# The last linear stage done per row block inside the attention loop, with keys and values split in place

## The diff under test

`phase4` is gone. Row block m is finished inside the attention loop while the next row block is computed: statistics at the end of its first unit, normalised rows at the end of the second, four transposes behind the scores of the third (`y_turn`), the product behind the scores of the fourth (`y_product`); both use `psT`, the bank that the query transposes use. Only the last row block is finished after the loop. The transposes of the attention's own rows (`x_turn`) move from ahead of the scores to behind them, and their low half (`x_low`) moves behind the row maxima. The matrix is loaded in the first batch and transposed and split in its fifth to seventh unit. Keys and values of the next batch are loaded per group onto the place of the low halves (`k_next` over `k_lo`, `v_next` over `v_lo`), behind the last use of that group, and split there. The output is stored straight from `x_out`.

```diff
+    b_xln, gbias = sb("b_xln", [P, E]), sb("b_gbias", [P, E])
+    bT_lo, bT_hi = (sb(n, [P, EC, P], F32R) for n in ("b_xT_lo", "b_xT_hi"))
+    k_in = nc.alloc_sbuf_tensor_at("k_in", [P, NKV, S], F32, offset=room[0] - 4 * E * 4)
...
     k_hi, k_lo = (sb(n, [P, NKV, S], F32R) for n in ("k_hi", "k_lo"))
+    k_next = nc.alloc_sbuf_tensor_at("k_next", [P, NKV, S], F32, offset=room[0] - NKV * S * 4)
     v_hi, v_lo = (sb(n, [P, TPB, NKV, HD], F32R) for n in ("v_hi", "v_lo"))
+    v_next = nc.alloc_sbuf_tensor_at("v_next", [P, TPB, NKV, HD], F32, offset=room[0] - NKV * S * 4)
...
+    W_TURNS_IN_T = 0
+    W_TURNS = {4: (0, 1), 5: (2,), 6: (3,)}
...
+    def finished(b, k, first):
+
+        return None if first and k < NKV else tile_of(b, k) - 1
...
# SyncE
+        def load_k(b, g):
+
+            sp.wait_ge(s["s_mm"], 2 * (U * (b - 1) + NKV + g + 1))
...
+        def load_v(b, g):
+
+            sp.wait_ge(s["o_mm"], U * (b - 1) + NKV + g + 1)
...
+        def turn_b(b, last):
+            if not last:
+                load_x(2 * b + 2, 0)
+            store(2 * b - 2, 0)
+            load_residual(2 * b, 0)
+            if not last:
+                load_x(2 * b + 3, 1)
+                load_k(b + 1, 0)
+            store(2 * b - 1, 1)
+            load_residual(2 * b + 1, 1)
+            if not last:
+                pieces(b + 1)
...
# VectorE
+        def between(b, k, last, first):
+            m, p = finished(b, k, first), 1 - k // NKV
+            n3 = ahead(b, k, 3, last)
+            if n3 and n3[1] % NKV == 0:
+                x_low(tile_of(*n3))
+            if first:
+                for c in W_TURNS.get(k, ()):
+                    last_low(c)
+            if m is not None and k % NKV == 2:
+                y_low(m)
+            if m is not None and k % NKV == 3:
+                y_finish(m, p)
...
             p_low(u)
-            if n3 and n3[1] % NKV == 0:
-                x_low(tile_of(*n3))
             if n2:
                 q_stats(u + 2, k % 2)
             if n1:
                 row_max(u + 1, (k + 1) % 2)
+            between(b, k, last, first)
+            if n1:
                 normalise(u + 1)
...
+            if m is not None and k % NKV == 0:
+                y_statistics(m, p)
+            if m is not None and k % NKV == 1:
+                y_normalised(m, p)
...
# GpSimd
+            if mt is not None and k % NKV == 0:
+                y_norm(mt)
+            if mt is not None and k % NKV == 1:
+                y_bias(mt, p)
...
# ScalarE, ahead of the exponentials
+            if m is not None and k % NKV == 2:
+                y_high(m)
...
# TensorE
+        def y_turn(m, q_before):
+            pe.wait_ge(s["b_xln"], m + 1)
+            pe.wait_ge(s["q_lo"], q_before)
+            for c in range(EC):
+                mm = pe.transpose(psT[:, c * P:(c + 1) * P], b_xln[:, c * P:(c + 1) * P], core.ident[:])
+            mm.then_inc(s["b_tr"], 1)
+
+        def y_product(m, q_before):
+            pe.wait_ge(s["b_xlo"], m + 1)
+            pe.wait_ge(s["q_lo"], q_before)
+            if isinstance(m, int) and m == 0:
+                pe.wait_ge(s["b_wlo"], EC)
+            three(psT[:], [((bT_hi[:, c, :], bT_lo[:, c, :]), (b_hi[:, c, :], b_lo[:, c, :])) for c in range(EC)]).then_inc(s["b_mm"], 1)
...
             p_turn(u)
+            if n1:
+                scores(u + 1, n1[0], n1[1] % NKV)
             if n3 and n3[1] % NKV == 0:
                 x_turn(tile_of(*n3), u + 2)
-            if n1:
-                scores(u + 1, n1[0], n1[1] % NKV)
+            if first:
+                for c in W_TURNS.get(k, ()):
+                    w_turn(c, u)
+            if m is not None and k % NKV == 2:
+                y_turn(m, turned)
+            if m is not None and k % NKV == 3:
+                y_product(m, turned)
...
             if n2:
+                if first and k in W_TURNS:
+                    pe.wait_ge(s["b_wlo"], W_TURNS[k][-1] + 1)
+                if m is not None and k % NKV == 2:
+                    pe.wait_ge(s["b_xlo"], m + 1)
+                if m is not None and k % NKV == 3:
+                    pe.wait_ge(s["b_out"], m + 1)
                 q_turn(u + 2, tile_of(*(n3 or n2)) + 1)
...
             unit(B - 1, k, True)
         out_project(U * B - 1, NT - 1, NKV - 1)
+        y_turn(NT - 1, U * B)
+        pe.wait_ge(s["b_out"], NT - 1)
+        y_product(NT - 1, U * B)
```

More of the change, by code:

```diff
@@ L1580, in attention_stage, with w_bank @@
     psQ, psT, psS, psP, psO, psY = core.bank[0], core.bank[1], core.bank[2:4], core.bank[4:6], core.bank[6], core.bank[7]
+    W_TURNS_IN_T = 0
+    W_TURNS = {4: (0, 1), 5: (2,), 6: (3,)}
+    def w_bank(c):
+        return psT if c == W_TURNS_IN_T else psQ
     names = ("wo_in0 wo_in1 w_hi w_lo x_in res_in kv_in x_out bn nmax fence veps rstd xln x_tr x_hi x_lo kv_hi kv_lo q_mm q_raw q_sq q_me q_rs q_scale q_tr q_hi q_lo "
-             "s_mm nbias exp rden norm_dve norm_pool p_tr p_hi p_lo o_mm o_hi o_lo g_mm y fence_dve").split()
+             "s_mm nbias exp rden norm_dve norm_pool p_tr p_hi p_lo o_mm o_hi o_lo g_mm y fence_dve "
+             "kv_next0 kv_next1 kv_next2 kv_next3 b_win b_gb b_wtr b_whi b_wlo b_bn b_veps b_rstd b_xln b_sum b_tr b_xhi b_xlo b_mm b_out").split()
     s = {n: core.sem("p3_" + n) for n in names}
@@ L1595, in weight_part, with w_part, k_and_v @@
         return src, wo_hi[:, GH * g:GH * (g + 1), :], wo_lo[:, GH * g:GH * (g + 1), :]
+    def w_part(w, c):
+        return w[:].rearrange("p i (q c) -> p i q c", c=EC)[:, :, :, c]
+    def finished(b, k, first):
+        return None if first and k < NKV else tile_of(b, k) - 1
+    def k_and_v(b, g):
+        if isinstance(b, int) and b == 0:
+            return k_in[:, g, :], v_in[:, :, g, :]
+        return k_next[:, g, :], v_next[:, :, g, :]
     def ahead(b, k, d, last):
@@ L1636, in sync_part @@
         load_x(0, 0)
-        load_kv(0)
+        load_kv_first()
         load_x(1, 1)
@@ L1644, in sync_part, with pieces @@
         load_residual(1, 1)
[L1646 to L1653, removed]
+        sp.wait_ge(s["kv_lo"], 2 * NKV)
+        sp.dma_start(b_wsum[:], core.wsum_d.rearrange("p (c n) -> p c n", c=EC)).then_inc(s["b_win"], 16)
+        load_x(2, 0)
+        load_x(3, 1)
+        sp.wait_ge(s["b_wtr"], 2)
+        sp.dma_start(gbias[:], core.gb_d.rearrange("(a n) -> a n", a=1).to_broadcast([P, E])).then_inc(s["b_gb"], 16)
+        def pieces(b):
+            for g in range(NKV):
+                load_v(b, g)
+                if g + 1 < NKV:
+                    load_k(b, g + 1)
+        def turn_b(b, last):
[10 more added lines that the diff above has]
+                pieces(b + 1)
+        load_k(1, 0)
+        pieces(1)
         with sp.Fori(1, B - 1) as b:
-            turn_b(b)
+            turn_b(b, False)
+        turn_b(B - 1, True)
         store(NT - 2, 0)
@@ L1736, in residual, with y_statistics, y_normalised, y_low @@
                                      op0=ALU.mult, op1=ALU.add).then_inc(s["y"], 1)
+        def y_statistics(m, p):
+            dve.wait_ge(s["y"], m + 1)
+            fence(dve, s["fence_dve"])
+            dve.bn_stats(b_stats[:], x_out[:, p, :]).then_inc(s["b_bn"], 1)
+            dve.wait_ge(s["b_bn"], 2 * m + 1)
+            fence(dve, s["fence_dve"])
+            dve.bn_aggr(b_mv, b_stats[:]).then_inc(s["b_bn"], 1)
+            dve.wait_ge(s["b_bn"], 2 * m + 2)
+            dve.tensor_scalar(b_veps, b_mv[:, 1:2], LN_EPS, None, ALU.add).then_inc(s["b_veps"], 1)
+        def y_normalised(m, p):
+            dve.wait_ge(s["b_rstd"], m + 1)
+            if isinstance(m, int) and m == 0:
+                dve.wait_ge(s["b_wtr"], 1)
+            dve.wait_ge(s["b_tr"], m)
+            dve.tensor_scalar(b_xln[:], x_out[:, p, :], b_mv[:, 0:1], b_rstd, ALU.subtract, ALU.mult).then_inc(s["b_xln"], 1)
+        def y_low(m):
+            dve.wait_ge(s["b_xhi"], m + 1)
+            dve.tensor_tensor(bT_lo[:], psT[:].rearrange("p (c n) -> p c n", c=EC), bT_hi[:].bitcast(F32),
+                              ALU.subtract).then_inc(s["b_xlo"], 1)
+        def y_finish(m, p):
+            dve.wait_ge(s["b_mm"], m + 1)
+            dve.wait_ge(s["b_sum"], m + 1)
+            dve.scalar_tensor_tensor(out=x_out[:, p, :], in0=psT[:], scalar=core.gate[:, 3:4], in1=x_out[:, p, :],
+                                     op0=ALU.mult, op1=ALU.add).then_inc(s["b_out"], 1)
+        def last_low(c):
+            dve.wait_ge(s["b_whi"], c + 1)
+            dve.tensor_tensor(w_part(b_lo, c), w_bank(c)[:].rearrange("p (i q) -> p i q", i=EC), w_part(b_hi, c).bitcast(F32),
+                              ALU.subtract).then_inc(s["b_wlo"], 1)
+        def between(b, k, last, first):
[10 more added lines that the diff above has]
+                y_finish(m, p)
         def unit(b, k, last, first=False):
@@ L1800, in vector_part @@
         residual(NT - 1, 1)
+        y_statistics(NT - 1, 1)
+        y_normalised(NT - 1, 1)
+        y_low(NT - 1)
+        y_finish(NT - 1, 1)
```

(177 more changed lines are left out.)

37 lines of the change are left out of this document (23 added, 14 removed).

## The computation

```python
x = x + jnp.tanh(g_xattn[0]) * _L0_xattn_ref(_layernorm(x), ctx_2048, ...)   # x is 8 x 256 x 512, float32
x = x + jnp.tanh(g_ffn[0]) * _L0_ffn_ref(_layernorm(x), w1, w2, w3)
x = x + jnp.tanh(g_xattn[1]) * _L1_xattn_ref(_layernorm(x), ctx_2048, Wq, Wk, Wv, Wo, q_norm_w, k_norm_w)
x = x + jnp.tanh(g_ffn[1]) * _L1_ffn_ref(_layernorm(x), ...)
# _L1_xattn_ref: 16 query heads, 4 key/value heads, head size 128
q = rms_norm((hidden @ Wq).reshape(B, S, 16, 128), q_norm_w)
probs = softmax(q @ k^T / sqrt(128)); out = probs @ v; return out.reshape(B, S, 2048) @ Wo
# _L1_ffn_ref: one 512 x 512 matrix made from the planes, and a bias
weight = einsum('oin,n->oi', sigmoid(pweight) - sigmoid(nweight), exps * sigmoid(mask_weight)) * scale[0]
return einsum('bsi,oi->bso', input, weight) + bias
```

## The kernel as it stood

| what | value |
|---|---|
| median of 3 runs | 1298.81 us (1298.43 to 1300.57) |
| the profiled execution | 1299.88 us, its span 1298.1 us |
| mean granted clock of TensorE | 0.973 of full speed |
| busy: TensorE, VectorE, ScalarE, GpSimd | 1191.2, 913.7, 757.1, 615.0 us |
| last stage, mean of one: statistics, their aggregate, epsilon | 0.69, 0.17, 0.25 us |
| last stage: power on GpSimd, normalised rows, bias add | 0.70, 0.54, 1.35 us |
| last stage: high half (ScalarE), low half (VectorE), finish (VectorE) | 0.60, 0.69, 0.74 us |
| splitting the matrix, 4 parts: high, low | 1.13, 1.09 us each |

### Profiler output for the unedited kernel

The page is one execution under the profiler, slowest core; times in us unless marked ns, Lnnn a source line. Parts: engine busy times, 40 slices in busy tenths (PEclk is TensorE's granted clock), DMA queues, the critical chain, the costliest instruction groups (busy, mean ns, idle before and its releaser), DMA issues. The chain is left out here.

```text
span 1298.1 us, 21876 instructions
## 1 busy us (share of the span) xinstructions
PE 1191.2 (92%) x7114; PEld 941.5 (73%) x7114; DVE 913.7 (70%) x1818; ACT 757.1 (58%) x1768; POOL 615.0 (47%) x604
## 2 busy tenths in 40 slices
PE   3899999999689999678999999999999999999588
PEld 3788888888434444356788888888888888888466
DVE  5578888876579998666666666766667666675385
ACT  3787777775378888555455555555555555554221
POOL 4224778886588775232333333333333333333053
PEclk8999999999899999888899999999999999999889
DMA  6465445533476754503001010010100101000142
GB/s 196 160 228 178 131 143 182 166 105 90 114 163 185 218 158 122 154 17 114 25 17 42 25 57 24 16 48 16 57 24 16 49 15 57 24 17 10 57 150 101
DMA packets 112711, 119.10 MB, mean 92 GB/s; under 512 B 67072, under 2 KB 71168, under 8 KB 112384
## 3 DMA queue, kind: packets, MB, share of 16 engines
q1 hardware_dynamic: 112640, 118.21, 29.9%
HBM read 75.20 MB, written 28.31 MB: 80 GB/s over the span
## 5 line engine op out<-in xcount | busy, mean ns | idle before, releaser
L1891 ACT ACTIVATE pr<-bank,s_nbias,q_scale 128x256 f32<-128x256 f32 x256 | 141.0, 561 | 204.9 <-DVE s_nbias L1714 204.9
L1821 POOL TENSOR_TENSOR pr<-pr,p_rden 128x512 f32<-128x512 f32 x64 | 98.9, 1546 | 194.9 <-DVE p_rden L1718 194.9
L1817 POOL TENSOR_TENSOR q_scale<-q_me,neg_half 128x4 f32<-128x4 f32 x64 | 64.7, 1011 | 121.5 <-DVE q_me L1697 121.5
L1810 POOL TENSOR_TENSOR q_sq<-q_raw 128x512 f32<-128x512 f32 x64 | 67.8, 1060 | 113.7 <-ACT q_raw L1879 113.7
L1718 DVE RECIPROCAL p_rden<-p_den 128x4 f32<-128x4 f32 x64 | 11.4, 178 | 153.3 <-ACT pr L1891 153.3
L1726 DVE TENSOR_TENSOR pT_lo<-bank,pT_hi 128x512 fp32r<-128x512 f32 x128 | 82.3, 684 | 51.3 <-ACT pT_hi L1900 51.1
L440 DVE SCALAR_TENSOR_TENSOR D<-bank,D 128x384 f32<-128x384 f32 x128 | 70.2, 553 | 61.9 <-PE bank L963 53.3
L1957 PE MATMUL bank<-wo_hi,oT_hi 128*128 128x512 f32 x256 | 103.5, 404 | 9.4 <-DVE wo_lo L1663 7.1
L1957 PE MATMUL bank<-wq_hi,a_xT_hi 128*128 128x512 f32 x256 | 106.6, 416 | 5.7 <-DVE a_xT_lo L1682 5.7
L1957 PE MATMUL bank<-pool_r,a_xT_hi 128*128 128x512 f32 x256 | 102.3, 400 | 0.0
L1957 PE MATMUL bank<-wo_hi,oT_lo 128*128 128x512 f32 x256 | 102.2, 399 | 0.0
(11 more groups left out here) (287 smaller groups left out, 3700.9 us busy)
## 6 DMA issues: line engine op xcount, KB each, us to landing
w_stage<-in_L_ffn_w SPq DMA_DIRECT2D x48, 512.0 KB, 3.9
w_int_scratch<-w_stage_int SPq DMA_DIRECT2D x24, 256.0 KB, 2.3
x_res<-in_x SPq DMA_DIRECT2D x8, 512.0 KB, 6.3
ctx_in<-in_ctx SPq DMA_DIRECT2D x8, 512.0 KB, 5.7
kT_scratch<-kT_out SPq DMA_DIRECT2D x8, 512.0 KB, 3.4
v_scratch<-v_out SPq DMA_DIRECT2D x8, 512.0 KB, 4.6
planes<-in_L_ffn_pweight SPq DMA_DIRECT2D x16, 256.0 KB, 3.1
planes<-in_L_ffn_nweight SPq DMA_DIRECT2D x16, 256.0 KB, 3.8
```

Source lines behind the costliest of these rows:

```text
L1810: pool.tensor_tensor(q_sq[:], q_raw[:], q_raw[:], ALU.mult).then_inc(s["q_sq"], 1)
L1817: pool.tensor_tensor(q_scale[:, p, :], q_me[:], core.neg_half[:, 0:GH], ALU.pow).then_inc(s["q_rs"], 1)
L1821: pool.tensor_tensor(pr[:, GH // 2:], pr[:, GH // 2:], rden[:, GH // 2:].unsqueeze(2).to_broadcast([P, GH // 2, S]), ALU.mult).then_inc(s[ ...
L1891: last = act.activation(pr[:, h, :], psS[h // 2][:, (h % 2) * S:(h % 2 + 1) * S], ACT.Exp, bias=nbias[:, h:h + 1], scale=q_scale[:, p, h:h ...
```

## Forecast, written ahead of the run

TensorE was taken to bound the attention loop (108.4 busy of 110.0 us). Terms 75.5 - 48.8 - 15 - 3.5 + 6 gave 14 us less, so 1285 us, range 1275 to 1295.

## On the chip

Run time went down by 0.58%.

The changed kernel takes 1291.78 us (median of 6 runs, 1289.89 to 1294.73), the kernel before 1299.57 us beside it: ratio 0.9942, 95% interval 0.9927 to 0.9957, some 7.8 us faster. The forecast was 1285 us, 1275 to 1295. The profiled execution spans 1289.5 us, against 1298.1.

A forecast was written before the change was run, and what follows sets the result against it.

The forecast's parts named there:

- the sum: Whole kernel: 75.5 - 48.8 - 15 - 3.5 + 6 = 14 us less, so 1285 us.
- VectorE's gap in the loop: TensorE's 0.95 us wait per row block for the low part of q, to shrink about 0.4 each, 6 us in all.
- the loop is bound by TensorE and pays 3.25 us for each row block of the last stage: Attention loop: TensorE 108.4 busy of 110.0 us; 15 of 16 row blocks at 3.25 us add 48.8 us.
- 75.5 us go behind the attention and 15 come back: After attention: 75.5 us go; the last row block's chain (about 10), last store (3.8) and lower clock (1) return 15.
- a lower clock: Last row block's product after the loop: 1 us allowed for a lower clock, within the 15 us put back.
- transposing and splitting the matrix in the first batch costs 3.5 us: First loop pass: transposing and splitting the weights costs TensorE some 3.5 us.
- the forecast's reason: Gap shrinks because scores precede the a_xln transposes and the longer fourth unit gives VectorE time before the crowded first unit.
- The rival named in the forecast: Loop: VectorE's added 3 us or so delays each block 1.5 us; 15 blocks cost 22 more, kernel 1310 us; slower 0.06.
- loads in place of the keys and values would not be waited for: Loop: keys and values have about two units between last use and next split, so no wait for their loads.

## Afterwards

### Why the prediction was right on the whole, and which step failed

The time came out inside the forecast range, on the side that was forecast, but the gain was little over half of the 14 us of the sum, and one step of the sum failed: that VectorE's gap in the loop would shrink.

The main cause of the gain: the last stage stood alone behind the attention for 75.5 us, and 17.9 of them passed before TensorE's first product there (it waited 8.9 us for the matrix to be read back, 1.2 for the normalised rows, 4.0 for the low halves). Finished row by row in the loop, only the last row block's chain and its store are left there, 14.4 us: 61.1 us less behind the attention. In the loop, TensorE was already busy 98% of the time, so next to nothing of its work was hidden: the attention took 53.0 us longer (49.4 up to the last but one unit, 3.7 behind it). 61.1 - 53.0 leaves 8.1 us, and the attention began 0.5 us sooner; the timed runs give 7.8. With all of the last stage's work on the row blocks left out, a single run took 1237.67 us, 54.1 less; from the start of the attention's first unit on it was 57.0 us shorter, and that is what the work costs in its new place. The change buys the start and the end of the stage, not its products.

Point by point:

- That the loop is bound by TensorE and pays 3.25 us for each row block of the last stage: right. A batch of two took 87.18 us with the stage and 80.86 without, 3.16 us a row block, of them 2.77 for the product and 0.36 for its transposes. That is 47.4 us for 15 row blocks; the sum said 48.8.
- That 75.5 us go behind the attention and 15 come back: right. 14.4 came back, 10.2 for the last row block's chain up to its finish on VectorE (1275.11 to 1285.36) and 4.1 for that finish and the store. The forecast put the first product behind the attention some 17 us after its end; it was 17.9, which does not enter the sum. Its product ran at a lower clock, as allowed for: the granted clock was 0.53 of full speed, near the lower of the two levels (1.2 GHz), between 1280 and 1285, after TensorE had stood idle 3.4 us for the normalised rows and 1.5 more ahead of the product; the matmuls began 0.43 us apart, against 0.23 in the loop.
- That transposing and splitting the matrix in the first batch costs 3.5 us: too much. The first batch grew by 3.8 us (94.48 to 98.30), of which one row block's last stage is 3.2, which leaves 0.7. In the kernel that splits the matrix but finishes no row block the first batch took 95.48 us, 1.0 over the kernel before. TensorE did wait 1.9 us for the low halves of the matrix, in the fifth unit, and yet that unit took 14.67 us against 15.35. The clock is a part of this: the granted clock was 0.78 of full speed in that unit in the kernel before, with 6.8 us at the lower level, and 1.00 in the changed kernel. So the difference of the batches is rough as a price of the matrix, and that it came out so low is luck in part.
- That VectorE's gap ahead of the second unit would shrink by 0.4 us a row block, 6 us in all: this step failed. Its 0.95 us is the gap of the first row block of a batch only; the second row block has 0.54. Half of the forecast's reason was right: behind the longer fourth unit the first takes 9.72 us and not 9.89, and the low half of q ends 11.33 us after that unit's start, not 11.78. But the scores, first in line now, wait for the low half of the keys (k_lo) as well, which VectorE makes behind the low half of q. Before, the four transposes of the attention's normalised rows (a_xln, 0.36 us) ran ahead of the scores and covered it. The waits that the profile shows grew from 0.95 and 0.54 us a batch to 1.39 and 0.40; counted as what a batch takes beyond the usual spacing of its matmuls and transposes, it stayed near 2.3 us. In place of a gain of 6 us there was none. With the order changed alone, in the kernel before, a batch took 80.62 us and not 80.31, and the kernel 1301.84 us (ratio 1.0013, 0.9998 to 1.0028): the order was no help. Of the 0.31 us, 0.15 are two output projections that take longer right behind the transposes, the rest is wait.
- The gap itself was there before, and its cause is where two steps stand in VectorE's queue: the normalised rows of the next row block (1.26 us) and the residual (0.74 us) ahead of the low halves of q and k. With these two moved behind the low halves, the changed kernel took 1280.58 us (ratio 0.9842, 0.9825 to 0.9859), a batch 85.54 us. The rival named in the forecast, that VectorE's new steps push everything later by 1.5 us a row block, did not come: without them the second unit still took 11.65 us, with them 11.79. (Its price does not add up either: 22 us on top of 1285 are 1307, not 1310.) They have a smaller share. The row maxima begin 3.36 us after the scores with the new statistics and 2.18 without. With the transposes of a_xln put back ahead of the scores, the wait moved on to the probabilities, the second unit took 11.67 us where it took 11.29 before the change, and a batch gained 0.05 us only (87.13).
- A term that the sum did not have: the output projection. It takes 22.66 us a batch and took 22.04. The changed kernel's two new small tiles shift the tiles behind them by 64 bytes a partition, and the projection's 12 matmuls take 2.80 us and not 2.76; and they take some 0.07 more right behind four transposes. With the small tiles placed last, it was 2.76 again and a batch 86.94 us; with 64 unused bytes in the kernel before, 2.80 and a batch 80.60 (ratio 1.0022, 1.0008 to 1.0036).
- That loads in place of the keys and values would not be waited for: right. ScalarE begins k_hi as soon as it is through with the high half of q, and no wait for a load stands among those of the loop. Whether these loads have any other cost was not tried alone.

The 6.9 us that a batch grew are thus 5.5 for two products, 0.7 for their transposes and 0.6 for the output projection, with the waits about unchanged. The forecast had 5.7: 6.5 for the stage less 0.8 of gap.

Over the whole kernel the forecast let the attention grow by 46.3 us (48.8 + 3.5 - 6), and it grew by 53.0. The 6 us of the gap did not come, what else the change did to the loop (0.55 us a batch: order, tiles and waits) took some 4, and the last but one unit took 0.9 more at a lower clock. Against that, the row blocks cost 1.4 less and the matrix 2.8 less than forecast. So 7.8 us came where 14 were forecast, and without the low price of the matrix it would have been about 5.

### What to carry to other kernels

Moving a stage into a loop that is full of the same engine saves the stage's start and end, not its work: price it as the idle time that goes, less what is left as the tail. Ahead of changing the order on one engine, list everything that the step that is now first waits for: short work ahead of it may have been covering the last of these. When an engine's queue feeds the critical one, put what is needed a unit later behind what is needed next; here that was worth more than the change itself.

### What the runs showed of the hardware that was not expected

- The place of operands in the memory shows in the matmul rate. Shifted by 64 bytes a partition, 12 matmuls of 128x512 took 2.80 us and not 2.76, while the values' six stayed at 1.36 to 1.40 and most of the query projection's twelves at 2.85 to 2.88. Shown in both directions; which operand it is, and why, stays open.
- The same 12 matmuls take 0.07 us more (2.83 against 2.76, and 2.88 against 2.80) when four transposes run right ahead of them and not the scores, while behind the last stage's product they take 2.77 in either place. The extra lies between the first matmul and the second, 0.31 us apart (942.52 and 942.83) where the others are 0.23; the first two of the query projection behind its transposes are 0.31 apart too (947.14 and 947.45). No cause was looked for.
- A wait of TensorE of about 2 us was followed by a lower clock in four of the eight profiled executions and not in the other four. Ahead of the last but one unit TensorE stood idle 2.01 us in the kernel before, and the granted clock stayed at 1.00; the same kernel with 64 unused bytes had 3.4 us at 0.50 from 1204.5 us, and the unit took 9.83 us and not 8.29.
- VectorE's normalising step took 1.26 us beside GpSimd's scaling of the probabilities (936.12 to 937.67) and 0.54 without it; k_lo, from two tiles in memory, 0.84 us beside GpSimd's square of q (939.25 to 940.29) and 0.41 without. The Trainium skill, "SBUF — State Buffer", section "SBUF: two separate sides", says that the two engines share a pair of ports as an exclusive lock, held for the whole instruction, when VectorE's has two inputs in SBUF and GpSimd's reads SBUF. k_lo has two such inputs and began at 939.73, inside GpSimd's square, and ended at 940.57, which is 0.28 us after GpSimd's end; a whole 0.41 us behind that end would be 0.13 later, so this trace agrees roughly. In the changed kernel that 0.43 us lies on the path to the scores of the second unit.
